# Last pass over the tokens moved beside the last eight pair blocks of the expert layer

**Profiler page.** The page is one execution under the profiler, slowest core; times in us unless marked ns, Lnnn a source line. Parts: engine busy times, 40 slices in busy tenths (PEclk is TensorE's granted clock), DMA queues, the critical chain, the costliest instruction groups (busy, mean ns, idle before and its releaser), DMA issues.

```text
span 1183.6 us, 16520 instructions
## 1 busy us (share of the span) xinstructions
PE 1034.1 (87%) x6152; PEld 886.6 (75%) x6152; DVE 641.1 (54%) x1379; ACT 525.5 (44%) x1078; POOL 368.1 (31%) x352
## 2 busy tenths in 40 slices
PE   4468999999999937886999999999999999999940
PEld 3347788888888825675877888888888888889930
DVE  7578776776777748685987557465400000000028
ACT  4334655554555455514554445444233323332445
POOL 1046545454445420003244132232223323322200
PEclk9789999999999978977999999999999999999975
DMA  9914234433443354352465325253555975555848
GB/s 301 262 54 147 87 98 122 145 106 110 132 126 120 120 191 160 123 237 114 156 254 218 129 107 200 103 183 127 199 202 196 359 303 200 199 205 195 332 143 284
DMA packets 100911, 208.65 MB, mean 176 GB/s; under 512 B 9850, under 2 KB 86150, under 8 KB 95840
## 3 DMA queue, kind: packets, MB, share of 16 engines
q1 hardware_dynamic: 89264, 176.27, 42.8%
q0 software_dynamic: 11568, 31.34, 7.9%
HBM read 159.86 MB, written 49.75 MB: 177 GB/s over the span
## 4 chain that ended last, share of the span: by engine, by line
PE 69%; DVE 13%; DMA 6%; ACT 6%; SPq 4%; issue 2%; POOL 0%; POOLq 0%; ACTq 0%; DVEq 0%
PE PS L1185 18%; PE PS L1175 17%; PE PS L1074 6%; PE PS L909 5%; PE PS L959 4%; PE PS L1013 3%; PE PS L968 3%; PE PS L1040 2%; PE PS L1084 2%; PE PS L1051 2%; DMA Z<-z_dram 2%; PE PS L1026 2%; SPq L2207 1%; SPq L2208 1%; DVE stats L1207 1%
## 5 line engine op out<-in xcount | busy, mean ns | idle before, releaser
L1175 PE MATMUL PS<-xgT,WE 128*128 128x256 f32 (+1 forms) x1248 | 259.3, 365 | 15.6 <-ACT xgT L1977 8.2
L1990 ACT ACTIVATE hT<-PS,WE 128x256 f32<-128x256 f32 (+1 forms) x312 | 140.1, 455 | 276.4 <-PE PS L1175 273.0
L1175 PEld LDWEIGHTS PS<-xgT,WE 128*128 128x128 f32 x1248 | 221.7, 193 | 46.2 <-ACT hT L1990 9.0
L1185 PE MATMUL PS<-WE,hT 128*128 128x256 f32 x1136 | 251.6, 379 | 0.0
L1185 PEld LDWEIGHTS PS<-WE,hT 128*128 128x128 f32 x1136 | 213.4, 190 | 27.7
L1730 DVE TENSOR_TENSOR y<-PS,WE 128x512 f32<-128x512 f32 (+1 forms) x39 | 25.1, 643 | 363.5 <-PE PS L1185 363.5
L2091 POOL DMA_INDIRECT result<-y,result_of x71 | 71.6, 1009 | 269.7 <-DVE y L1730 259.3
L2080 POOL DMA_INDIRECT xg<-xn_dram,token_of x71 | 73.4, 1033 | 141.6 <-DVE result_of L1646 120.3
L909 PE MATMUL PS<-XT,Wf 128*128 128x256 f32 x384 | 92.6, 398 | 0.0
L909 PEld LDWEIGHTS PS<-XT,Wf 128*128 128x128 f32 x384 | 75.5, 202 | 10.4
L2049 POOL TENSOR_TENSOR prob<-prob,row_sum 128x512 f32<-128x512 f32 x56 | 58.7, 1048 | 60.1 <-DVE row_sum L1380 59.8
(11 more groups left out here) (238 smaller groups left out, 1590.5 us busy)
## 6 DMA issues: line engine op xcount, KB each, us to landing
WE<-in_experts SPq DMA_DIRECT2D x39, 2180.0 KB, 9.0
wgu<-in_w_gate SPq DMA_DIRECT2D x32, 256.0 KB, 2.8
wgu<-in_w_up SPq DMA_DIRECT2D x32, 256.0 KB, 3.2
wdn<-in_w_down SPq DMA_DIRECT2D x32, 256.0 KB, 3.2
both<-result SPq DMA_DIRECT2D x16, 512.0 KB, 8.7
table<-zeros POOLq DMA_DIRECT2D x1, 5160.0 KB, 32.0
rows<-table SPq DMA_DIRECT2D x32, 129.0 KB
X<-in_x SPq DMA_DIRECT2D x8, 512.0 KB, 8.5
```

Of the source, the lines that this page charges most:

```text
L1175: m = e.matmul(PS[:, FIRST_H_BANK + nth % HR, 0:rows], W1[n % WR][:, k, c * P:(c + 1) * P], xgT[:, n % 2, k, 0:rows], start=k == 0, stop=k ...
L1185: m = e.matmul(PS[:, u.bank, j * D:(j + 1) * D], hT[:, n % 2, c, j * P:(j + 1) * P], W2[n % WR][:, c, :], start=c == 0, stop=c == KF - 1)
L1990: e.activation(hT[:, n % 2, c, 0:rows], PS[:, FIRST_H_BANK + (KF * n + c) % HR, 0:rows], ACT.Gelu_apprx_tanh, bias=b1[n % WR][:, c:c + 1], ...
```

**Starting point.**

- median of 3 runs: 1186.17 us (1184.54 to 1188.18)
- the profiled execution: 1185.77 us, its span 1183.6 us
- TensorE (PE) busy: 1034.1 us, 87%
- VectorE (DVE) busy: 641.1 us, 54%
- ScalarE (ACT) busy: 525.5 us, 44%
- GpSimd (POOL) busy: 368.1 us, 31%
- bytes moved by DMA: 208.65 MB, mean 176 GB/s
- DMA engines from 900 to 950 us: busy 0.88, 304 GB/s
- DMA engines from 1152 to 1184 us: busy 0.86, 285 GB/s

**Task.**

```python
gate_scores = softmax(x @ Wg + bg)
topk_scores, topk_idx = top_k(gate_scores, 2)
topk_scores = topk_scores / (sum(topk_scores, -1) + 1e-8)
for e in range(8):
    h = gelu(x @ W1[e] + b1[e])
    y = h @ W2[e] + b2[e]
    output = output + y * combine_w[..., e:e + 1]
g = silu(output)
x = x + s * g
```

**Patch.** The seven singles are put between pair blocks, from block 17 on, so that the last eight blocks (31 to 38, "late") are pairs. The order of the early results in DRAM is unchanged, but each early tile is scattered twice, to `result1` and to `other1`; late tiles go to `other1` alone. Both are filled with zeros during the first layer (8 MB in all). The eight quarters of the last pass, over the early results, are done two to a block in blocks 32 to 35 (`weigh`, `mix`, `gate1`, `store`), with five places for `xs` and three for `both`. For each late tile, the rows of `x`, `s` and weights are gathered beforehand (`late_rows`), and the result of each token's other choice is gathered from `other1` (`late_other`, three places). Sum, gate and product follow a block or two later (`late_sum`, `late_gate`, `late_rest`), and the finished rows are scattered over the output (`late_put`), each block's two after those of the block before. The last block's W2 product is done in two halves in two banks. Silu is written with tanh. Some semaphores are merged, and rows are gathered three blocks ahead instead of two.

```diff
-SLOT_TILES = [2] * PAIR_SLOTS + [1] * SINGLE_SLOTS
-SLOT_AT = [sum(SLOT_TILES[:n]) for n in range(len(SLOT_TILES))]
+LATE, FIRST_SINGLE = 8, 17
+BLOCKS = [(2, 2 * n) for n in range(PAIR_SLOTS)]
+for n in range(SINGLE_SLOTS):
+    BLOCKS.insert(FIRST_SINGLE + 2 * n, (1, 2 * PAIR_SLOTS + n))
+SLOT_TILES, SLOT_AT = [tiles for tiles, _ in BLOCKS], [at for _, at in BLOCKS]
 NSLOT = len(SLOT_TILES)
+EARLY, LAST = NSLOT - LATE, NSLOT - 1
+LATE_AT, LATE_TILES = SLOT_AT[EARLY], 2 * LATE
+assert all(BLOCKS[EARLY + n] == (2, LATE_AT + 2 * n) for n in range(LATE))
 TILES1 = sum(SLOT_TILES)
...
+ZERO_ROWS = 4 * P
+ZERO_AT = [ex for ex in range(4, E0) if ex % GROUP != 2][:TOPK * T // ZERO_ROWS]
...
-XS_AT = CHUNKS + 3
+XSR, BR, OR = 5, 3, 3
+XS_AT, LATE_ROWS_AT = CHUNKS + 1, CHUNKS + 2
+MIXED_AT = [[], [0, 1], [2, 3], [4, 5], [6, 7]]
+LAGGED = EARLY + len(MIXED_AT)
...
-    for n in range(2):
+    for n in range(XR):
...
-        if n + 2 < NSLOT:
-            add("load_rows1", n + 2)
+        if n + XR < NSLOT:
+            add("load_rows1", n + XR)
         add("w1", n)
         if n + 1 < NSLOT:
             add("xg_turn", n + 1)
...
             spectra(ch + 2)
         if ch < CHUNKS:
             add("bind", ch)
-        add("w2", n)
+        mixed = MIXED_AT[n - EARLY] if EARLY <= n < LAGGED else ()
+        if EARLY + 2 <= n <= LAGGED + 1:
+            add("late_gate", n - 2)
+            add("late_rest", n - 2)
+        if n > LAGGED:
+            add("late_sum", n - 1)
+            add("late_gate", n - 1)
+            add("late_rest", n - 1)
+        for q in mixed:
+            add("weigh", q)
+            add("mix", q)
+        for q in mixed:
+            add("gate1", q)
+        if n < LAST:
+            add("w2", n)
+        else:
+            for j in range(2):
+                add("w2_last", j)
+        for q in mixed:
+            add("store", q)
+        if EARLY < n <= LAGGED:
+            add("late_sum", n - 1)
         if n % 2 == 0:
             for later in (ch + 1, ch + 2):
                 if later < CHUNKS:
                     add("magnitudes", later)
         if ch - 1 < CHUNKS:
             add("inverse", ch - 1)
-        add("y1_out", n)
+        if n < LAST:
+            add("y1_out", n)
+        if n == LAST - 1:
+            add("late_put", EARLY + 3)
+        if EARLY <= n + 1 < NSLOT:
+            add("late_other", n + 1)
+        if n == LAGGED:
+            for m in range(3):
+                add("late_put", EARLY + m)
+        if n == LAST - 1:
+            for m in range(EARLY + 4, LAST):
+                add("late_put", m)
         if n + WR < NSLOT:
             add("load_weights", n + WR)
-        if n == XS_AT:
-            add("load_xs")
+        if XS_AT <= n < XS_AT + XSR:
+            add("load_xs", n - XS_AT)
+        if n + 1 == EARLY:
+            for q in range(BR):
+                add("load_both", q)
+        if n >= LATE_ROWS_AT:
+            for _ in range(min(SLOT_TILES[n], len(late_rows))):
+                add("late_rows", late_rows.pop(0))
+        if n + 2 == EARLY:
+            add("late_select")
...
+    def wait_results1(w, until):
+
+        for i in range(YR):
+            if i < until:
+                w.wait_ge(y_out[i], y1_landed(i, until))
+
+    def wait_stored(w, until):
+
+        for i in range(min(XSR, until)):
+            w.wait_ge(stored[i], 16 * len(range(i, until, XSR)))
 
...
+            elif what == "w2_last":
+                j, = at
+                u = use["w2_last", j]
+                fill_from(u)
+                for c in range(KF):
+                    w.wait_ge(gelu_done, KF * LAST + c + 1)
+                    m = e.matmul(PS[:, u.bank, 0:D], hT[:, LAST % 2, c, j * P:(j + 1) * P], W2[LAST % WR][:, c, :],
+                                 start=c == 0, stop=c == KF - 1)
...
+        def late_sum(n, j):
+            i = n - EARLY
+            tile = 2 * i + j
+            u = use["w2_last", j] if n == LAST else use["w2", n]
+            w.wait_ge(free[u.bank], u.emptied)
+            w.wait_ge(late_step, late_n.n)
+            e.scalar_tensor_tensor(out=other[:, i % OR, j, :], in0=y1[:, n % YR, j, :], scalar=own_weight[:, tile:tile + 1],
+                                   in1=other[:, i % OR, j, :], op0=ALU.mult, op1=ALU.add).then_inc(late_summed, 1)
+
+        def late_scale(n):
+            i = n - EARLY
+            w.wait_ge(other_in[i % OR], 32 * (i // OR + 1))
+            for j in range(2):
+                tile = 2 * i + j
+                e.tensor_scalar(other[:, i % OR, j, :], other[:, i % OR, j, :], other_weight[:, tile:tile + 1], None,
+                                ALU.mult).then_inc(late_step, late_n.step())
+
+        def late_rest(n, some):
+            i = n - EARLY
+            tiles = slice(2 * i + some.start, 2 * i + some.stop)
+            z, gate = other[:, i % OR, some, :], gate_late[:, i % 2, some, :]
+            w.wait_ge(late_gated, tiles.stop)
+            e.scalar_tensor_tensor(out=z, in0=gate, scalar=1.0, in1=z, op0=ALU.add, op1=ALU.mult).then_inc(
+                late_step, late_n.step())
+            w.wait_ge(late_step, late_n.n)
+            e.scalar_tensor_tensor(out=z, in0=z, scalar=0.5, in1=fin[:, tiles, D:2 * D], op0=ALU.mult, op1=ALU.mult).then_inc(
+                late_step, late_n.step())
+            w.wait_ge(late_step, late_n.n)
+            m = e.tensor_tensor(fin[:, tiles, 0:D], fin[:, tiles, 0:D], z, ALU.add)
+            m.then_inc(late_ready, tiles.stop - tiles.start)
...
+            elif what == "w2_last":
+                j, = at
+                u = use["w2_last", j]
+                if j == 0:
+                    late_scale(LAST)
+                filled_by(u)
+                w.wait_ge(weights_in[LAST % WR], weights1_landed(LAST))
+                w.wait_ge(y_out[LAST % YR], y1_landed(LAST % YR, LAST))
+                e.tensor_tensor(y1[:, LAST % YR, j, :], PS[:, u.bank, 0:D], b2[LAST % WR], ALU.add).then_inc(free[u.bank], 1)
+                w.wait_ge(free[u.bank], u.emptied)
+                late_sum(LAST, j)
+                late_rest(LAST, slice(j, j + 1))
+            elif what == "mix":
+                q, = at
+                first, second = both[q % BR][:, 0, :, :], both[q % BR][:, 1, :, :]
+                for j in range(4):
+                    t = 4 * q + j
+                    w.wait_ge(weighed, t + 1)
+                    m = e.scalar_tensor_tensor(out=first[:, j, :], in0=second[:, j, :], scalar=weight1[:, t, 1:2],
+                                               in1=first[:, j, :], op0=ALU.mult, op1=ALU.add)
+                m.then_inc(mixed1, 1)
+            elif what == "store":
+                q, = at
+                first, second = both[q % BR][:, 0, :, :], both[q % BR][:, 1, :, :]
+                x_four, s_four = xs[q % XSR][:, 0, :, :], xs[q % XSR][:, 1, :, :]
+                w.wait_ge(gated1, q + 1)
+                w.wait_ge(x_in[q % XSR], 32 + 32 * (q // XSR + 1))
+                e.scalar_tensor_tensor(out=first, in0=second, scalar=1.0, in1=first, op0=ALU.add, op1=ALU.mult).then_inc(
+                    scaled1, 1)
+                w.wait_ge(scaled1, 2 * q + 1)
+                e.scalar_tensor_tensor(out=first, in0=first, scalar=0.5, in1=s_four, op0=ALU.mult, op1=ALU.mult).then_inc(
+                    scaled1, 1)
+                w.wait_ge(scaled1, 2 * q + 2)
+                e.tensor_tensor(x_four, x_four, first, ALU.add).then_inc(out_ready, 1)
...
+        def late_gate(n, j):
+            i = n - EARLY
+            w.wait_ge(late_summed, 2 * i + j + 1)
+            if i >= 2:
+                w.wait_ge(late_ready, 2 * (i - 1))
+            e.activation(gate_late[:, i % 2, j, :], other[:, i % OR, j, :], ACT.Tanh, scale=0.5).then_inc(late_gated, 1)
...
                     e.activation(hT[:, n % 2, c, 0:rows], PS[:, FIRST_H_BANK + (KF * n + c) % HR, 0:rows],
                                  ACT.Gelu_apprx_tanh, bias=b1[n % WR][:, c:c + 1], scale=1.0).then_inc(gelu_done, 1)
-            elif what == "last":
+            elif what == "late_gate":
+                n, = at
+                for j in range(2):
+                    late_gate(n, j)
+            elif what == "w2_last":
+                late_gate(LAST, *at)
+            elif what == "weigh":
+                q, = at
                 w.wait_ge(weight1_ready, 2)
-                e.activation(shift[:, 0:1], shift[:, 0:1], ACT.Silu)
-
-                def weigh(q):
-                    w.wait_ge(both_in[q], 32)
-                    for j in range(4):
-                        t = 4 * q + j
-                        e.activation(both[q][:, 0, j, :], both[q][:, 0, j, :], ACT.Identity, bias=0.0,
-                                     scale=weight1[:, 0, t:t + 1]).then_inc(weighed, 1)
-
-                weigh(0)
-                for q in range(QUARTERS):
-                    if q + 1 < QUARTERS:
-                        weigh(q + 1)
-                    first = both[q][:, 0, :, :]
```

(146 more changed lines are left out.)

110 lines of the change are left out of this document (77 added, 33 removed).

**Outcome.** The edit hardly moved the run time (-0.46%).

The change made the kernel slightly faster: 1181.12 us (median of 6 runs, 1179.86 to 1182.02) against 1186.88 us (6 runs, 1184.54 to 1188.18), a ratio of 0.9954 with a 95% interval of 0.9942 to 0.9967. That is a gain of 5.8 us where 28 were forecast. The profiled execution of the changed kernel took 1182.02 us, its span 1180.3 us.

The account below looks back on a forecast made before the run. TensorE was taken to set the pace where the change acts. From 1186.2 us, 37 came off the end and 9 were added for waits (7 in blocks 32 to 35, 2 elsewhere): 1158 us, range 1147 to 1171.

Parts of the forecast that it names:

- 46.7 us behind the last matmul would come off, and about 10 us stay: Behind the last matmul: the change removes 46.7 us of idle TensorE and leaves 10 us, a gain of 37 us.
- the rest of the tail is 6 us: Behind the last matmul: 3 us of half-block arithmetic plus one scatter make 6 us; queued GpSimd puts add 4 us.
- VectorE has 14.5 us of work in a mixed block: Blocks 32 to 35: two quarters each at about 5.3 us plus about 4 us, 14.5 us, as long as the block.
- DMA is the tighter side: From block 31 to 35: 420 GB/s needed against 304 shown; late second quarters, with 7 us of TensorE waits expected.
- a wait of TensorE costs its length: Blocks 32 to 35: TensorE waits were put at 7 us, with no separate term for a slower clock.
- 2 us are lost elsewhere: Outside blocks 32 to 35: 2 us of TensorE waits, from the second scatter and the zeros.

**Why the prediction was wrong.**

The forecast was 1158 us, within 1147 to 1171, and the kernel took 1181.12 us, so it was faster as forecast, but by 5.8 us and not by 28. The main cause is two losses of about equal weight. GpSimd scatters the finished rows of the last eight blocks in eight pairs, which wait for each other's landing and end long behind the matmuls: without these waits the kernel took 1170.69 us, and 9.8 us went from the end. And in the four blocks into which the last pass over the early results was moved, its quarters come late beside the weight loads, and TensorE stops: with the weights' bytes taken out of that traffic the kernel took 1166.46 us, and 12.4 us went from these blocks. With both edits it took 1159.45 us. That this is near the forecast is in part luck: its end is still 5 us longer than forecast, and its mixed blocks lose 4 us less.

- **That 46.7 us behind the last matmul would come off, and about 10 us stay.** The first half held. The second half is the step that failed most: 24.9 us stayed. Of the last block's work I counted the arithmetic (3 us) and one scatter (3 us), and for the queue of scatters ahead of it 4 us. The diff showed what was needed to count it properly: scatters begin only when all quarters are stored and block 36 is done, there are eight pairs, and each must land before the next. In the trace a pair takes 4.5 to 5.0 us: two issues of about 1 us with 0.3 us between them, and 2.2 to 2.3 us until the next may go. Eight of them at 4.6 us from 1136.2 us on end at 1173 us even without a pause, and TensorE was done at 1155.4 us. Putting the scatters still later, so that the last block's gather came early, made the kernel slower, 1193.87 us, with one pair every 4.53 us: the chain sets the end and not the last block's data.
- **That the rest of the tail is 6 us.** Without the waits for landing the tail was 15.1 us. VectorE, held up by the gather for the last block, was done 5.4 us behind the last matmul and not 3; the last scatter was issued at 6.9 us and landed 2.3 us later. The other 5.9 us lie between that landing and the end of the span. The forecast had no term for them. The kernel before did not have them either: it ended 0.4 us behind the landing of its last store.
- **That VectorE has 14.5 us of work in a mixed block, as long as the block, and costs nothing.** The size was about right (its own prices, four mixes of 0.48 and three steps of 1.2 us, give 5.5 us a quarter and not 5.3): in the changed kernel VectorE was busy 13.2 and 13.7 us in two mixed blocks of 14.25 and 14.60 us. With the weights' bytes taken away it was busy 14.45 of 15.32 us, and nearly all of the chain of waits up to the request for the last quarter was its work. By that chain the 3.3 us that TensorE still lost there are mostly this term, which was put at nothing; no run isolates it.
- **That DMA is the tighter side, and the second quarter of each block comes late and stops ScalarE's gelus and TensorE.** The mechanism was right. The size, 7 us, was off: 15.7 us. The forecast had 420 GB/s asked and about 304 to be had, and then let the weights fetched ahead absorb most of it. The engines moved 348 GB/s at 0.97 busy and that did not do: a quarter took up to 14.9 us, and ScalarE stood 5.4 us at one quarter and 7.8 us at the last. With only the bytes of the weights taken away, the loss fell to 3.3 us. Whether fewer bytes or an earlier place in the queue is what a quarter needs was not tested.
- **That a wait of TensorE costs its length.** After stops of 4.8 and 5.1 us the granted clock was 0.50 for some microseconds, and the 20 matmuls behind each took 7.56 and 6.50 us instead of 4.58. About 5 of the 15.7 us are clock. The stops of 0.8 and 1.6 us that are left without the weights' bytes had no such cost: the clock stayed at 1.00, and the 20 matmuls behind each took 4.58 us.
- **That 2 us are lost elsewhere.** Block 13 began 5.3 us later in the changed kernel's profiled execution, and the blocks behind it, outside the mixed ones, saved 2.5 us of waits that the old order had (a wait for weights and one at the singles among them), 2.8 us in all. How much of the 5.3 us belongs to the second scatter, the zeros or the merged semaphores was not isolated; the same point lies between 812.2 and 815.3 us in the five executions profiled with that part of the kernel unchanged, and at 809.96 us in the one of before, so up to 3 us of it may be the spread between executions.

In sum, 46.7 us less 24.9 is 21.8 us gained at the end, where 37 were forecast; 15.7 us lost in the mixed blocks, less 2.5, plus 5.3, is 18.5 us lost ahead of it, where 9 were forecast. The rest, 3.3 us, is the difference of the two profiled spans; the medians differ by 5.8 us.

**What to carry to other kernels.**

Work moved from the end into a stage that an engine bounds is free only as far as every shared resource has room there: add up the bytes asked of DMA in that stage, weights included, and compare them with what a busy stretch of the same profile moves, and let no engine that feeds the bounding one stand at a load in program order. An engine whose added work is as long as the stage needs a price of its own. A chain of transfers that must land one after the other has a length, count times period; it has to be laid against the time from its first possible start to the end of the bounding engine before anything is called hidden. A stop of TensorE can cost more than its length: here stops of 4.8 and 5.1 us were followed by the slow clock, and stops of 0.8 and 1.6 us were not.

**What was not expected of the hardware.**

- The span ends 5.9 us behind the landing of the last GpSimd scatter, in all five kernels that end with one: in the changed kernel the last issue starts at 1172.07 us, the landing comes 2.3 us later, and the span ends at 1180.3 us; with late scatters to places of their own the figures are 1159.00, 2.3 and 1167.2 us. The kernel before ends with a SyncE store: its issue starts at 1180.30 us, it lands 2.9 us later, and the span ends at 1183.6 us, 0.4 us behind. No row says what the 5.9 us are.
- A GpSimd scatter of 128 rows of 1 KB has no cheap completion even when DMA has little else to move: 2.4 us from the start of the issue to the landing at 1142 us in the changed kernel, and the same at 1180 us in the kernel with all late scatters put last.
- TensorE's granted clock fell to half behind stops of 4.8 and 5.1 us, and was back at 1.00 in the window from 1097 us on after the first and in the one from 1118 us on after the second. Behind stops of 0.8 and 1.6 us, in the kernel without the weights' bytes, it stayed at 1.00.
